# Attention with the value matmuls in pairs of steps, and the score tiles ahead of them

**Profiler page.** One profiled execution on the slowest core, in us unless ns is written; L12 is line 12 of the kernel. 1 busy time (PEld: TensorE's weight loads), 2 busy tenths in 40 slices (PEclk: granted clock), 3 DMA queues, 4 the chain that ended last, 5 costly groups with the idle time before them and its releaser, 6 DMA issues.

```text
span 1750.9 us, 26174 instructions
## 1 busy us (share of the span) xinstructions
PE 1625.1 (93%) x7190; PEld 884.2 (50%) x7190; DVE 1124.6 (64%) x2690; ACT 990.5 (57%) x2063; POOL 432.4 (25%) x632
## 2 busy tenths in 40 slices
PE   5878886899999999999999999999999969999995
PEld 4334332565555555555555555555555535344442
DVE  4644843676677677667767767776776545665545
ACT  2344452566666666666666666666666545554442
POOL 2000000344333333433433443333334200000000
PEclk7989987899999999999999999999999989999997
DMA  2000000000000000000000000000000100000000
GB/s 82 0 1 1 0 13 12 4 7 18 11 6 16 10 6 10 16 6 10 14 9 10 6 16 10 6 16 10 6 10 13 47 1 1 0 0 1 1 0 24
DMA packets 53953, 18.99 MB, mean 11 GB/s; under 512 B 43308, under 2 KB 52888, under 8 KB 53912
## 3 DMA queue, kind: packets, MB, share of 16 engines
q1 hardware_dynamic: 53912, 18.49, 4.0%
HBM read 9.04 MB, written 1.05 MB: 6 GB/s over the span
## 4 chain that ended last, share of the span: by engine, by line
PE 84%; DVE 8%; ACT 4%; issue 1%; SPq 1%; DMA 0%; POOL 0%; DVEq 0%; ACTq 0%; POOLq 0%
PE bank L1169 17%; PE bank L1156 15%; PE scores_ps L1130 10%; PE scores_ps L1131 8%; PE bank L1119 7%; PE scores_ps L1260 4%; PE bank L1177 4%; PE bank L1236 3%; PE bank L1260 3%; PE scores_ps L1113 2%; PE scores_ps L1072 1%; ACT ot L533 1%; SPq L304 1%; PE scores_ps L992 1%; PE scores_ps L1044 1%
## 5 line engine op out<-in xcount | busy, mean ns | idle before, releaser
L401 POOL TENSOR_SCALAR AR<-AR,rowinv 128x640 f32<-128x640 f32 (+7 forms) x512 | 379.9, 746 | 686.6 <-DVE rowinv L832 673.8
L827 DVE CUSTOM_DVE_ANT_0 AR<-scores_ps,AR 128x640 f32<-128x640 f32 (+7 forms) x512 | 382.3, 751 | 174.0 <-PE scores_ps L1131 151.1
L519 ACT ACTIVATE AR<-AR,negmax 128x640 f32<-128x640 f32 (+7 forms) x512 | 391.0, 768 | 6.3 <-DVE negmax L827 6.1
L1156 PEld LDWEIGHTS bank<-consts,AR 128*128 128x128 f32 x2304 | 266.1, 141 | 166.2 <-issue 97.8
L1169 PE MATMUL bank<-AR,v_head 128*64 128x512 f32 (+3 forms) x1536 | 332.4, 511 | 0.0
L1156 PE MATMUL bank<-consts,AR 128*128 128x128 f32 x2304 | 320.0, 275 | 1.5 <-ACT AR L543 1.5
L543 ACT ACTIVATE AR<-bank 128x512 f32<-128x512 f32 (+3 forms) x384 | 187.8, 489 | 222.6 <-PE bank L1156 218.4
L857 DVE COPY AR<-bank 128x512 f32<-128x512 f32 (+3 forms) x384 | 211.8, 552 | 83.1 <-PE bank L1156 76.2
L1130 PE MATMUL scores_ps<-k_hi,qA 128*128 128x512 f32 (+3 forms) x384 | 157.4, 410 | 3.4 <-DVE negmax L827 2.0
L1130 PEld LDWEIGHTS scores_ps<-k_hi,qA 128*128 128x128 f32 x384 | 72.2, 188 | 174.5 <-issue 104.1
L1130 PE MATMUL scores_ps<-k_hi,qB 128*128 128x512 f32 (+3 forms) x384 | 136.9, 356 | 0.0
(11 more groups left out here) (258 smaller groups left out, 2049.5 us busy)
## 6 DMA issues: line engine op xcount, KB each, us to landing
v_head<-AR SPq DMA_DIRECT2D x32, 256.0 KB, 2.9
wq<-in_L_attn_W_qkv SPq DMA_DIRECT2D x16, 64.0 KB, 1.8
wk<-in_L_attn_W_qkv SPq DMA_DIRECT2D x32, 32.0 KB, 1.7
wo<-in_L_attn_W_out SPq DMA_DIRECT2D x16, 64.0 KB, 1.7
out<-AR SPq DMA_DIRECT2D x4, 256.0 KB, 2.9
AR<-in_L_wmod SPq DMA_DIRECT2D x2, 384.0 KB
AR<-in_L_ffn_expert_w SPq DMA_DIRECT2D x1, 768.0 KB
AR<-in_L_ffn_expert_w SPq DMA_DIRECT2D x1, 512.0 KB
```

Of the source, the lines that this page charges most:

```text
L401: g.tensor_scalar(probs[c][j][h], probs[c][j][h], rowinv[:, 8 * c + i:8 * c + i + 1], 1.0, ALU.mult, ALU.mult).then_inc(sem("probs_ready"), 1)
L519: A(probs[c][j][h], biased[i % 2][:, 0:width[c][j]], ACT.Exp, scale=-1.0, bias=negmax[:, 8 * c + i:8 * c + i + 1], accum_out=rowsum[:, 8 * ...
L827: V.tensor_tensor_reduce(out=biased[i % 2][:, 0:n], in0=sp_[:, 0:n], in1=bias_tab[h][:, S - n:S], scale=-HEAD ** -0.5, scalar=3e38, op0=AL ...
L1156: t = nc.tensor.transpose(bank[4 + h][:, j * P:(j + 1) * P], probs[c][j][h][:, s * P:(s + 1) * P], ident)
```

**Timings so far.**

- median of 3 runs: 1753.47 us (1753.41 to 1756.07)
- the profiled execution: 1752.73 us, span 1750.9 us
- PE busy: 1625.1 us (93%)
- DVE, ACT, POOL busy: 1124.6 us (64%), 990.5 us (57%), 432.4 us (25%)
- value matmuls, L1169: 1536 records, 332.4 us
- transposes, L1156: 2304 records, 320.0 us
- exponentials, L519 ACT: 512, 391.0 us, mean 768 ns
- copies out of bank 4, L543 ACT: 384, mean 489 ns
- reciprocals, L832 DVE: 512, 77.8 us
- low parts of q, L811 DVE: mean 684 ns, two for each projection of q
- chain that ended last: PE 84%, DVE 8%, ACT 4%

**Task.**

```python
def _L1_attn_ref(inputs, W_qkv, W_out):
    ...
    q = qkv[..., :Q_DIM].reshape(B, S, NUM_Q_HEADS, HEAD_DIM).transpose(0, 2, 1, 3)
    k = qkv[..., Q_DIM:Q_DIM + KV_DIM].reshape(B, S, NUM_HEADS, HEAD_DIM).transpose(0, 2, 1, 3)
    v = qkv[..., Q_DIM + KV_DIM:].reshape(B, S, NUM_HEADS, HEAD_DIM).transpose(0, 2, 1, 3)
    k = jnp.repeat(k, NUM_QUERIES, axis=1)
    v = jnp.repeat(v, NUM_QUERIES, axis=1)
    ...
    bias = ALIBI_SLOPES[:, None, None] * rel[None, :, :]
    scores = jnp.einsum('bhqd,bhkd->bhqk', q, k) / math.sqrt(HEAD_DIM)
    scores = scores + bias[None]
    causal = pos[:, None] >= pos[None, :]
    scores = jnp.where(causal[None, None], scores, -jnp.inf)
    attn = jax.nn.softmax(scores, axis=-1)
    out = jnp.einsum('bhqk,bhkd->bhqd', attn, v)
    out = out.transpose(0, 2, 1, 3).reshape(B, S, Q_DIM)
    return out @ W_out
```

**Patch.** Four things change. (1) `values` runs in pairs: in an even step TensorE multiplies the two blocks before, one behind the other, and in an odd step none. For that `pt` has three buffers for each query head in place of two. (2) In an even step the score tiles now come between the transposes and the pair; in an odd step they follow the transposes. (3) The output projection moves from step 0 to step 1 of a group, ScalarE runs one waiting exponential before it copies bank 6, and the projections of the next head are spread by a plan (one in step 3 of a short group, three in steps 3, 5 and 6 of a long one). VectorE takes the low part of the first one in step 0 of the long group, and adds the output projection in step 2. (4) VectorE takes the reciprocals of a step's tiles in one instruction, GpSimd fetches the slopes earlier and makes the bias tables after its scalings, and the loads of the next head are written in another order. In step 6 of a long group there is now one tile, and in step 7 two.

```diff
--- before.py
+++ after.py
@@ -128,7 +128,7 @@
     width = [[(4 * c + j + 1) * P for j in range(4)] for c in range(2)]
     probs = [[[take(width[c][j]) for h in range(2)] for j in range(4)] for c in range(2)]
     biased = [take(S) for _ in range(2)]
-    pt = [[take(CH) for _ in range(2)] for h in range(2)]
+    pt = [[take(CH) for _ in range(3)] for h in range(2)]
     bias_tab = [take(S) for h in range(2)]
     wv = take(KV_HEADS * HEAD)
 
@@ -213,16 +213,17 @@
         return masks[:, m % 8, (m // 8) * CH:(m // 8) * CH + CH]
 
     FIRST_TILES = 15
-    PROJ_STEP = 3
+
+    TILE_PLAN = {1: [(1, (0, 1)), (1, (2, 3)), (1, (4, 5)), (1, (6, 7)), (2, (0, 1)), (2, (2, 3)), (2, (4,)), (2, (5, 6))],
+                 0: [(1, (7,)), (1, ()), (1, ()), (1, ())]}
+    PROJ_PLAN = {0: {3: 0}, 1: {3: 1, 5: 2, 6: 3}}
+
+    def proj_at(k, s, last):
+        n = PROJ_PLAN[k % 2].get(s)
+        return None if last or n is None else 4 * (k // 2) + n
 
     def tiles_at(gg, k, s, last):
-
-
-
-        if k % 2:
-            ahead, ii = (1, (2 * s, 2 * s + 1)) if s < 4 else (2, (2 * s - 8, 2 * s - 7) if s < 7 else (6,))
-        else:
-            ahead, ii = 1, (7,) if s == 0 else ()
+        ahead, ii = TILE_PLAN[k % 2][s]
         if last and k + ahead > 3:
             return []
         ng, nk = (gg, k + ahead) if k + ahead < 4 else (gg + 1, k + ahead - 4)
@@ -314,17 +315,31 @@
         v_view = v_all.rearrange("p t (h d) -> p t h d", d=HEAD)
         for b in range(B):
             sp.dma_start(v_head[b][:, :, :], v_view[:, 8 * b:8 * b + 8, 0, :]).then_inc(sem(f"v_loaded{b}"), 16)
-        with sp.Fori(0, KV_HEADS - 1) as g:
-            sp.wait_ge(sem("proj_done"), 8 * g + 8)
-            sp.dma_start(wq[:, :], w_qkv[:, bass.ds(g * P + P, P)]).then_inc(sem("wqk_loaded"), 16)
+        def load_qk(g):
+
+            sp.wait_ge(sem("proj_done"), 8 * g)
+            sp.dma_start(wq[:, :], w_qkv[:, bass.ds(g * P, P)]).then_inc(sem("wqk_loaded"), 16)
             for r in range(2):
-                sp.dma_start(wk[:, r * HEAD:(r + 1) * HEAD], w_qkv[:, bass.ds(g * HEAD + (KCOL + HEAD), HEAD)]).then_inc(sem("wqk_loaded"), 16)
-            for b in range(B):
-
-                sp.wait_ge(sem("av_done"), 2 + STEPS * g + 12 * (b + 1))
-                sp.dma_start(v_head[b][:, :, :], v_all[:, 8 * b:8 * b + 8, bass.ds(g * HEAD + HEAD, HEAD)]).then_inc(sem(f"v_loaded{b}"), 16)
-            sp.wait_ge(sem("wout_done"), 1 + 4 * g + 4)
-            sp.dma_start(wo[:, :], w_out[bass.ds(g * P + P, P), :]).then_inc(sem("wo_loaded"), 16)
+                sp.dma_start(wk[:, r * HEAD:(r + 1) * HEAD], w_qkv[:, bass.ds(g * HEAD + KCOL, HEAD)]).then_inc(sem("wqk_loaded"), 16)
+
+        def load_v(g, b):
+
+            sp.wait_ge(sem("av_done"), 3 + STEPS * (g - 1) + 12 * (b + 1))
+            sp.dma_start(v_head[b][:, :, :], v_all[:, 8 * b:8 * b + 8, bass.ds(g * HEAD, HEAD)]).then_inc(sem(f"v_loaded{b}"), 16)
+
+        def load_wo(g):
+            sp.wait_ge(sem("wout_done"), 1 + 4 * g)
+            sp.dma_start(wo[:, :], w_out[bass.ds(g * P, P), :]).then_inc(sem("wo_loaded"), 16)
+
+        load_qk(1)
+        with sp.Fori(0, KV_HEADS - 2) as g:
+            load_v(g + 1, 0)
+            load_qk(g + 2)
+            load_v(g + 1, 1)
+            load_wo(g + 1)
+        load_v(KV_HEADS - 1, 0)
+        load_v(KV_HEADS - 1, 1)
+        load_wo(KV_HEADS - 1)
         for b in range(B):
             sp.wait_ge(sem(f"v_loaded{b}"), 16 * KV_HEADS)
         sp.wait_ge(sem("late_cleared"), 1)
@@ -380,40 +395,44 @@
 
             pool.sem_inc(sem("pool_waited"), 1)
 
-        def bias_tables(gg):
+        def head_slopes(gg):
             if not isinstance(gg, int):
                 pool.wait_ge(sem("bias_ready"), gg + 0)
                 apart()
             g.tensor_copy(slopes[:, :], slope8[:, bass.ds(gg * 2, 2)]).then_inc(sem("slopes_ready"), 1)
+
+        def bias_tables(gg):
             pool.wait_ge(sem("slopes_ready"), gg + 1)
             apart()
             for h in range(2):
                 last = g.tensor_scalar(bias_tab[h], rel[:, :], slopes[:, h:h + 1], 1.0, ALU.mult, ALU.mult)
             last.then_inc(sem("bias_ready"), 1)
 
-        def scale_group(gg, k):
-            c = k % 2
-            for j in range(4):
-                for h in range(2):
-                    i = 2 * j + h
-                    pool.wait_ge(sem("rowinv_ready"), TILES * gg + 8 * k + i + 1)
-                    apart()
-                    g.tensor_scalar(probs[c][j][h], probs[c][j][h], rowinv[:, 8 * c + i:8 * c + i + 1], 1.0, ALU.mult, ALU.mult).then_inc(sem("probs_ready"), 1)
+        def scale_tile(gg, k, i):
+            c, j, h = k % 2, i // 2, i % 2
+            pool.wait_ge(sem("rowinv_ready"), TILES * gg + 8 * k + i + 1)
+            apart()
+            g.tensor_scalar(probs[c][j][h], probs[c][j][h], rowinv[:, 8 * c + i:8 * c + i + 1], 1.0, ALU.mult, ALU.mult).then_inc(sem("probs_ready"), 1)
 
         pool.wait_ge(sem("v_copied_act"), NT)
         pool.wait_ge(sem("v_copied_dve"), NT)
+        head_slopes(0)
         bias_tables(0)
-        scale_group(0, 0)
+        for i in range(8):
+            scale_tile(0, 0, i)
 
         def body(gg, first, last):
             for k in range(4):
-                if k == 3 and not last:
+                ng, nk = (gg, k + 1) if k < 3 else (gg + 1, 0)
+                if k == 3 and last:
+                    continue
+                if k == 2 and not last:
+                    head_slopes(gg + 1)
+                for i in range(8):
+                    scale_tile(ng, nk, i)
+                if k == 2 and not last:
                     pool.wait_ge(sem("biased_ready"), TILES * gg + TILES)
                     bias_tables(gg + 1)
-                if k < 3:
-                    scale_group(gg, k + 1)
-                elif not last:
-                    scale_group(gg + 1, 0)
 
         heads(pool, body)
         for b in range(B):
@@ -540,17 +559,21 @@
                     lo = max(0, s - 4 * c) * P
                     act.wait_ge(sem("ptA_done"), E_ + 1)
                     act.wait_ge(sem("av_done"), E_ + 1)
-                    A(pt[0][s % 2][:, lo:CH], bank[4][:, lo:CH], ACT.Copy).then_inc(sem("ptA_copied"), 1)
+                    A(pt[0][(step0[k] + s) % 3][:, lo:CH], bank[4][:, lo:CH], ACT.Copy).then_inc(sem("ptA_copied"), 1)
+                    ready = tiles_before(gg, k, s, first, last)
+                    for ng, nk, i, _ in ready[:1]:
+                        exp_tile(ng, nk, i)
                     if s == 0 and not (first and k == 0):
-                        act.wait_ge(sem("av_done"), 2 + E_)
+                        act.wait_ge(sem("av_done"), 3 + E_)
                         out_copy(4 * gg + k - 1)
-                    for ng, nk, i, _ in tiles_before(gg, k, s, first, last):
+                    for ng, nk, i, _ in ready[1:]:
                         exp_tile(ng, nk, i)
-                    if k % 2 and PROJ_STEP <= s < PROJ_STEP + 4 and not last:
-                        proj_hi(gg + 1, 2 * (k - 1) + s - PROJ_STEP, k // 2)
+                    n = proj_at(k, s, last)
+                    if n is not None:
+                        proj_hi(gg + 1, n, k // 2)
 
         heads(act, body)
-        act.wait_ge(sem("av_done"), 2 + STEPS * KV_HEADS)
+        act.wait_ge(sem("av_done"), 3 + STEPS * KV_HEADS)
         out_copy(4 * KV_HEADS - 1)
         norm(6)
         tables("gelu_and_others")
@@ -827,9 +850,11 @@
             V.tensor_tensor_reduce(out=biased[i % 2][:, 0:n], in0=sp_[:, 0:n], in1=bias_tab[h][:, S - n:S], scale=-HEAD ** -0.5, scalar=3e38,
                                    op0=ALU.add, op1=ALU.min, accum_out=negmax[:, 8 * c + i:8 * c + i + 1]).then_inc(sem("biased_ready"), 1)
 
-        def row_inverse(T, c, i):
+        def row_inverse(T, c, i, m=1):
+
             dve.wait_ge(sem("probs_exp"), T + 1)
-            V.reciprocal(rowinv[:, 8 * c + i:8 * c + i + 1], rowsum[:, 8 * c + i:8 * c + i + 1]).then_inc(sem("rowinv_ready"), 1)
+            cols = slice(8 * c + i - m + 1, 8 * c + i + 1)
+            V.reciprocal(rowinv[:, cols], rowsum[:, cols]).then_inc(sem("rowinv_ready"), m)
 
         dve.sem_inc(sem("ptB_copied"), 1)
         dve.sem_inc(sem("acc_added"), 1)
@@ -839,6 +864,7 @@
             bias_tile(0, T // 8, T % 8, T)
             if T >= 2:
                 row_inverse(T - 2, (T - 2) // 8, (T - 2) % 8)
+        row_inverse(FIRST_TILES - 1, 1, 6, 2)
 
         def add_head(m, k):
 
@@ -854,22 +880,23 @@
                     lo = max(0, s - 4 * c) * P
                     dve.wait_ge(sem("ptB_done"), E_ + 1)
                     dve.wait_ge(sem("av_done"), E_ + 1)
-                    V.tensor_copy(pt[1][s % 2][:, lo:CH], bank[5][:, lo:CH]).then_inc(sem("ptB_copied"), 1)
-                    for ng, nk, i, T in tiles_at(gg, k, s, last):
-                        bias_tile(ng, nk, i, T)
-                        if i >= 2:
-                            row_inverse(T - 2, nk % 2, i - 2)
```

(54 more changed lines are left out.)

**After the run.** The kernel now needs 1.8% less time.

The changed kernel took 1722.58 us, median of four runs (1719.72 to 1723.9), beside 1753.81 us for the kernel before: a ratio of 0.9817, 95% interval 0.98 to 0.9834, or 31.2 us less.

The account below looks back on a forecast made before the run. The prediction took TensorE, busy 895 of 900 us, to bound the kernel as long as nothing makes it wait. Gains of 46 us minus 27 us given back made about 19 us less: 1734 us, range 1710 to 1758 us.

Parts of the forecast that it names:

- both terms: Over 32 halves of a head: 46 us gained on TensorE, and 27 us given back in waits.
- TensorE's own cost counts in the loop: Between 400 and 1300 us TensorE is busy 895 of 900 us, so its own cost counts unless it must wait.
- A value run has a fixed cost of 0.14 us: In half a head 12 value runs become 6, each saving a fixed 0.14 us: 0.84 us.
- The first score matmul gains 0.10 us: In nine steps of half a head, scores behind transposes instead of values mostly lose 0.10 us: about 0.6 us saved.
- the prediction had them rise by 0.2: Transposes follow value runs more often than before, which takes 0.2 us off the gain in half a head.
- The wait ahead of the output projection goes: Moving the output projection hides its short wait for the copy: about 0.2 us saved in half a head.
- ScalarE is late for step 2 of a short group: Two exponentials and bank 6's copy precede step 1's copy, for which step 2's transposes wait: about 0.6 us of TensorE.
- VectorE's low part of q delays the next scores: The low part of q, ahead of a long group's first bias tiles, delays the next scores: about 0.25 us.
- The sum, 46 gained and 27 given back: Over 32 halves, 1.45 us gained and 0.85 lost in each: about 19 us less, so 1734 us.
- The way to the other side: Pairing saves little, some 30 us, and short-step waits are twice the estimate, 54 us: 1778 us; slower had chance 0.13.

**Why the prediction was right in its direction and too small in both terms.**

The main cause of the 31 us is that TensorE makes half as many value runs, a run being the value matmuls that follow each other with no other kind between. With the pairs taken apart again, and all else as changed, the kernel took 1781.0 us and not 1722.6; with the values directly behind the transposes the same step was worth 34 us (1746.9 against 1712.6), and there half a head went from 33.95 to 32.74 us in the traces, 0.90 of it in the value runs themselves. One path from before to after is: supporting changes (the moved output projection, the plan of the projections, the merged reciprocals and the rest) minus 6.5 us, pairs minus 34.3, score tiles ahead of the pair plus 10.0.

- *TensorE's own cost counts in the loop.* Right. It was busy for 895 of 900 us before, and by the distances between the starts of its groups half a head became 1.05 us shorter, 34 us in all beside the 31 measured.
- *A value run has a fixed cost of 0.14 us, and six go in half a head: 0.84 us.* Right: a pair took 1.87 us where two runs took 2.00, and the value runs fell by 0.90 us in half a head.
- *The first score matmul gains 0.10 us when it stands behind transposes and not behind values, in nine of twelve steps: 0.6 us.* This step failed in its place and size. That matmul, of 512 columns, went from 0.34 to 0.32 us. The gain lay one group earlier: eight transposes took 0.97 us with values behind them and 0.79 to 0.84 with scores behind them, since the weights of a value matmul (64 columns, half the width) were not loaded until the transposes had run out (the weight loader stood 0.17 us), while those of full-width scores were loaded during them. Before, all twelve runs of transposes in half a head had values behind them; after, one has. Without waits the transposes fell by 1.68 us in half a head; the prediction had them rise by 0.2.
- The Trainium skill, TensorEngine Tiling (Array Packing), Key Properties, says that a change of tiling mode drains TensorE, unlike a change of tile. The trace agrees: the loader stopped between transposes of 128 columns and values of 64 (0.17 us on the way in, 0.81 us until the value run was over) and not between the two kinds of full width.
- *The wait ahead of the output projection goes when it moves to step 1: 0.2 us.* Right in long groups, wrong as a sum. In long groups it came 0.46 us after the last score matmul before the change and 0.12 us after it, so 0.34 went. In short groups a new wait came: the output projection started 1.03 us after the six transposes of step 1, where 0.65 is enough, and the 0.38 take it all back. With the score tile ahead of the pair, the pair that completes bank 6 begins 1.93 us after the transposes of step 0 and not 0.96, and ScalarE copies the bank later.
- *ScalarE is late for step 2 of a short group: 0.6 us.* Right in size and source: 0.37 us before the transposes and 0.30 inside them. ScalarE's copy began at 823.06, behind an exponential of 1.14 us that had begun at 821.93. The 0.30 came by a path that the prediction did not name: VectorE sat 1.05 us for the same exponential, to take the reciprocals of two tiles in one instruction, and made its own copy of step 1 only then, from 823.44. With this exponential moved behind the copy of step 1, both waits went.
- *VectorE's low part of q delays the next scores: 0.25 us.* Right in kind, too small by half: 0.56 us. The scores came 1.40 us after the transposes, not 0.84, and with the low part put behind the bias tiles 0.85.
- *The sum, 46 gained and 27 given back.* The distances in the trace give 2.66 us gained and 1.61 us lost in half a head: 85 and 52 us over 32 halves. Both predicted terms were little more than half of these, so their errors partly cancel in the difference, 19 us forecast and 31 measured. That the forecast of 1734 us came within 12 us of the measured 1722.6 is in that part luck.
- *The way to the other side: pairs save little, and the waits are twice the estimate, 54 us, so 1778 us.* The waits were double (52 us). The gain, which it put at some 30 us, was 85.

The part of the change that has the score tiles first in even steps was no gain as a whole, and the prediction did not price it apart. It cost 34 us with one block in each step and 10 with pairs. The cost lies at the start of the short group: with the values first in that one step alone, and the score tiles first elsewhere, the kernel took 1708.0 us, less than either pure order (1712.6 and 1722.6), and the stretch from step 0 to step 3 fell from 7.84 to 7.30 us. In the other even steps the new order is then worth about 4.6 us, the difference to the 1712.6; the intervals of the two kernels (0.9713 to 0.9747 and 0.9751 to 0.9783) lie apart by little. The waits that are left are linked: moving one exponential behind ScalarE's copy of step 1 gained 9.9 us of an expected 21, since VectorE's add then came late for the next projection, and moving the low part of q gained 4 us, not clear of the spread.

Why the order costs three times as much with one block in each step as with pairs is seen in part in the traces. With one block in each step and the values first, TensorE has no wait in the loop. With the scores first, the transposes of step 1 in a long group came 0.71 us after the value run ahead of them, not 0.37, the scores behind them 1.50 us after the transposes, not 0.84, and the scores of step 5 after 1.16 us, not 0.63. That is 1.5 us of waits in half a head, which took 35.11 us and not 33.95. With pairs the order added only about 0.55: 1.61 us of waits with the scores first, and 1.06 with the pair first (the transposes of step 2 in a short group took 1.09 us, not 0.53, and the scores of step 1 in a long group came after 1.29 us, not 0.79). No run took these waits out one by one.

Not settled: which of the supporting changes makes the 6.5 us, and what the pairs would be worth without them, as no run has the pairs alone.

**What to carry to other kernels.**

Where one engine is busy nearly all the time, count its runs by kind and price both sides of each seam by the distance from start to start, the side before the run as well as the run itself. Grouping the half-width matmuls paid at both ends of a run here, while it made the steps uneven and found the other engines late in the short ones. Look there for what a step's result releases, and keep that first: here the one place where values had to come early was the step whose result ScalarE copies.

**What the runs showed of the hardware beyond the expected.**

Eight float32 transposes of 128x128 cost 0.79 us with full-width matmuls behind them and 0.97 us with half-width ones, at a granted clock of 1.00 in both traces. The loss shows as idle of the weight loader, not as idle of TensorE, whose row has no bracket there. Likewise an idle of 0.31 us in a bracket of TensorE, before scores that waited for VectorE's bias, stood for 0.56 us of distance from start to start.
